# Three attention stages with paired heads: two row tiles per score, one ring of double banks, unrolled rounds

### Which function is being tuned?

```python
# x: (8, 512, 128); h = 16 heads, dh = 8
x = x + 0.5 * ffn(layernorm(x))     # inside: attention, then a mixture of experts
x = x + attn(layernorm(x))          # q and k turned by rope
x = x + 0.5 * ffn(layernorm(x))
# each attention:
scores = einsum('bqhd,bkhd->bhqk', q, k) / sqrt(dh)
ctx    = einsum('bhqk,bkhd->bqhd', softmax(scores), v)
```

### What does the change do?

Heads are paired. A pair's two heads lie in rows 0 to 63 and 64 to 127 of the stacks, 48 rows of products each, and three rows of maxima against ones. A score step issues two matmuls, one per half of the rows, each into its own bank of a double bank. VectorE takes the maxima of both in one instruction of 1,024 columns. Keys and queries take turns in one ring of three double banks, apply-V has two banks, the transposed maxima go through the second of these, and all rounds are unrolled. Features of q and k are permuted: GpSimd permutes the weights once, the stores to DRAM write the parts apart, and the stack loads read longer runs.

```diff
-        self.q_stack = [sb(f"q_stack{i}", [P, HEADS, SEQ], BF16) for i in range(2)]
-        self.k_stack = [sb(f"k_stack{i}", [P, HEADS, SEQ], BF16) for i in range(2)]
+        self.q_stack = [sb(f"q_stack{i}", [P, PAIRS, SEQ], BF16) for i in range(2)]
+        self.k_stack = [sb(f"k_stack{i}", [P, PAIRS, SEQ], BF16) for i in range(2)]
...
-        self.q_dram = dram("q_dram", [BATCH, HEADS, DH, PARTS, SEQ], BF16)
+        self.q_dram = dram("q_dram", [BATCH, PARTS, P, SEQ], BF16)
...
+def permute_weights(k, pool, permuted):
+
+    for i, w in enumerate([k.w_qkv[:, 0:D], k.w_qkv[:, D:2 * D]]):
+        pool.tensor_copy(k.w_qk[:, i, :].rearrange("i (f c q) -> i f c q", f=2, q=PAIRS // 2),
+                         w.rearrange("i (f q c) -> i f c q", f=2, q=PAIRS // 2)).then_inc(permuted, 1)
+    for i in range(4):
+        pool.tensor_copy(k.a_qk[:, i, :].rearrange("i (f c q) -> i f c q", f=2, q=PAIRS // 2),
+                         k.a_w[:, i, :].rearrange("i (f q c) -> i f c q", f=2, q=PAIRS // 2)
+                         ).then_inc(permuted, 1)
+    pool.wait_ge(permuted, 6)
...
-def clear_stacks(k, i, cleared, pool):
-    pool.memset(k.q_stack[i][:].bitcast(F32), 0.0).then_inc(cleared, 1)
-    pool.memset(k.k_stack[i][:].bitcast(F32), 0.0).then_inc(cleared, 1)
...
+def set_ones(k, i, cleared, pool):
+    for m in range(2):
+        pool.memset(k.k_stack[i][m * ROW_TILE + 32:(m + 1) * ROW_TILE, :, :], 1.0).then_inc(cleared, 1)
...
-        for s, i in enumerate(slots):
-            sp.dma_start(stack[par][s * DH:(s + 1) * DH, h, :],
-                         parts[b, h, :, i].rearrange("h d t -> d h t")).then_inc(sem, 16)
+        for slot, n, i in ((0, 3, 0), (3, 2, 1), (5, 1, 2)):
+            sp.dma_start(k.q_stack[par][rows(slot, n), pairs, :],
+                         q[i].unsqueeze(0).to_broadcast([n, DH, PAIRS // 2 * SEQ])).then_inc(sem, 16)
+            sp.dma_start(k.k_stack[par][rows(slot, n), pairs, :], kk[0:n]).then_inc(sem, 16)
...
+    ring_order = []
+    for step in range(BATCH * UNITS + LAG):
+        if step >= LAG:
+            ring_order.append(("keys", step - LAG))
+        if step < BATCH * UNITS:
+            ring_order.append(("queries", step))
+    ring_place = {tile: n for n, tile in enumerate(ring_order)}
...
-        ps_q = pb("ps_q", [P, RING, SEQ])
-        ps_k = pb("ps_k", [P, 2, 2, SEQ])
-        ps_o = pb("ps_o", [P, SEQ])
+        ring = pb("ring", [P, 3, 2, SEQ])
+        ps_o = pb("ps_o", [P, 2, SEQ])
...
+                await_ring("queries", r * UNITS + n)
+                out = ring_slot("queries", r * UNITS + n)
+                for m in range(2):
+                    last = pe.matmul(out[:, m], k.q_stack[r % 2][rows_of(m, MAX_ROW), pair, t * P:(t + 1) * P],
+                                     k.k_stack[r % 2][rows_of(m, MAX_ROW), pair, :], start=True, stop=True)
+                last.then_inc(q_scored, 1)
...
+                await_ring("keys", b * UNITS + v)
+                out = ring_slot("keys", b * UNITS + v)
+                for m in range(2):
+                    rows = rows_of(m, MAX_ROW + PARTS)
+                    last = pe.matmul(out[:, m], k.k_stack[b % 2][rows, pair, kt * P:(kt + 1) * P],
+                                     k.q_stack[b % 2][rows, pair, :], start=True, stop=True)
...
+            for r in range(BATCH + 1):
+                for w, two in units_of(r):
+                    if two and two[0] < BATCH:
+                        score_keys(*two)
+                    if r < BATCH:
+                        score_queries(r, w)
                     if two:
+                        n = two[0] * BLOCKS + two[1] - PV_LAG
+                        if 0 <= n < BATCH * BLOCKS:
+                            apply_v(*divmod(n, BLOCKS))
...
-                        dve.tensor_reduce(maxes[:, n:n + 1], ps_q[:, unit_of(n) % RING], AX.X,
+                        half, c = divmod(w, TILES_Q // 2)
+                        dve.wait_ge(q_scored, UNITS * r + w + 1)
+                        dve.tensor_reduce(by_pair[:, half, :, c], ring_slot("queries", r * UNITS + w), AX.X,
                                           ALU.max).then_inc(q_maxed, 1)
```

More of the change, by code:

```diff
@@ L488, in _ @@
             if rope:
-                sp.dma_start(table[:], k.a["rope"].rearrange("s p t -> p s t")).then_inc(t_loaded, 16)
+                for f in range(2):
+                    for s in range(2):
+                        sp.dma_start(table[f * P // 2:(f + 1) * P // 2, s],
+                                     by_member(k.a["rope"][s])[f]).then_inc(t_loaded, 16)
             for n, (b, s) in enumerate(items):
                 when_split(sp, n)
-                sp.dma_start((k.q_dram, k.k_dram)[s][b].rearrange("h d i t -> (h d) i t"),
+                sp.dma_start((k.q_dram, k.k_dram)[s][b].rearrange("i p t -> p i t"),
                              part[:, n % SLOTS]).then_inc(stored[n % SLOTS], 16)
@@ L713, in attend, with ring_slot, units_of, load_stack @@
         block = ctx.enter_context(nc.Block())
[L715 to L740, removed]
+        def ring_slot(kind, n):
+            return ring[:, ring_place[kind, n] % 3]
+        def units_of(r):
+            for w in range(UNITS):
+                yield w, divmod(r * UNITS + w - LAG, UNITS) if r * UNITS + w >= LAG else None
+        def load_stack(sp, b, half):
+            load_parts(k, sp, b, b % 2, half, loaded[half])
+        def load_max(sp, b, half):
             sp.wait_ge(m_split, 2 * b + half + 1)
             for i in range(PARTS):
-                sp.dma_start(k.q_stack[par][MAX_ROW + i:MAX_ROW + i + 1, half * HALF:(half + 1) * HALF, :],
-                             m_part[:, half, i, :]).then_inc(m_loaded[half], 16)
+                for m in range(2):
+                    at = m * ROW_TILE + MAX_ROW + i
+                    sp.dma_start(k.q_stack[b % 2][at:at + 1, half * PAIRS // 2:(half + 1) * PAIRS // 2, :],
+                                 m_part[m * HM // 2:(m + 1) * HM // 2, half, i, :]
+                                 ).then_inc(m_loaded[half], 16)
         o_rows = k.o_dram.rearrange("(g c) (j t) -> j g c t", g=4, j=GROUPS)[:, :, 0:VW, :]
@@ L823, in _ @@
         def _(pe):
[L824 to L835, removed]
@@ L849, in turn_maxes, with await_ring, rows_of @@
-            def turn_maxes(count, half, more):
-                pe.wait_ge(q_maxed, MAXES * count - (0 if half else HM) + (2 if more else 0))
-                pe.transpose(ps_q[0:HM, TURN[half] % RING, 0:P], maxes[:, half * HM:(half + 1) * HM],
+            def await_ring(kind, n):
+                place = ring_place[kind, n]
+                if place >= 3:
+                    before, m = ring_order[place - 3]
+                    pe.wait_ge(exp_done if before == "keys" else q_maxed, m + 1)
+            def rows_of(m, n):
+                return slice(m * ROW_TILE, m * ROW_TILE + n)
@@ new lines, in score_queries @@
+            def score_queries(r, n):
+                pair, t = divmod(n, TPB)
+                if n == 0:
+                    pe.wait_ge(loaded[0], 16 * STACK_LOADS * (r + 1))
+                if n == TILES_Q // 2:
+                    pe.wait_ge(loaded[1], 16 * STACK_LOADS * (r + 1))
+                await_ring("queries", r * UNITS + n)
+                out = ring_slot("queries", r * UNITS + n)
+                for m in range(2):
+                    last = pe.matmul(out[:, m], k.q_stack[r % 2][rows_of(m, MAX_ROW), pair, t * P:(t + 1) * P],
+                                     k.k_stack[r % 2][rows_of(m, MAX_ROW), pair, :], start=True, stop=True)
+                last.then_inc(q_scored, 1)
@@ L854, in turn_maxes, with score_keys @@
+            def turn_maxes(b, half):
+                pe.wait_ge(q_maxed, UNITS * b + UNITS // 2 * (half + 1))
+                moved = GROUPS * (b - 1) + 2 if half == 0 else GROUPS * b
+                if moved > 0:
+                    pe.wait_ge(o_moved, moved)
+                pe.transpose(ps_o[0:HM, 1, 0:P], maxes[:, half * HM:(half + 1) * HM],
                              k.ident[:]).then_inc(m_turned, 1)
-            def score_keys(b2, par, v):
-                j, half, g = v // 8, v % 8 // 4, v % 4
-                head = 4 * j + g
+            def score_keys(b, v):
+                j, kt, two = v // 8, v % 8 // 2, v % 2
+                pair = 2 * j + two
@@ L860, in score_keys @@
                 if v == 0:
-                    pe.wait_ge(m_loaded[0], 16 * PARTS * b2 + 16 * PARTS)
+                    pe.wait_ge(m_loaded[0], 16 * 2 * PARTS * (b + 1))
                 if v == UNITS // 2:
[L863 to L867, removed]
-                    last = pe.matmul(ps_k[:, v % 2, i], k.k_stack[par][:, head, kt * P:(kt + 1) * P],
-                                     k.q_stack[par][:, head, :], start=True, stop=True)
@@ new lines, in score_keys, with apply_v @@
+                await_ring("keys", b * UNITS + v)
+                out = ring_slot("keys", b * UNITS + v)
+                for m in range(2):
```

(111 more changed lines are left out.)

206 lines of the change are left out of this document (75 added, 131 removed).

### What did one profiled run look like?

The page is one execution under the profiler, slowest core; times in us unless marked ns, Lnnn a source line. Parts: engine busy times, 40 slices in busy tenths (PEclk is TensorE's granted clock), DMA queues, the critical chain, the costliest instruction groups (busy, mean ns, idle before and its releaser), DMA issues. The chain is left out here.

```text
span 2011.3 us, 35175 instructions
## 1 busy us (share of the span) xinstructions
PE 1714.8 (85%) x11904; PEld 717.2 (36%) x11904; DVE 1430.8 (71%) x2665; ACT 1132.9 (56%) x1538; POOL 431.0 (21%) x469
## 2 busy tenths in 40 slices
PE   1599999999588957699999999259999999958895
PEld 1222222222366954122222223222222222236794
DVE  7898878885462237888888883689887888546223
ACT  6347767777433424267767776434776777742342
POOL 5510000000145544300000000250000000014554
PEclk9879999999779987699999999587999999967997
DMA  6532322320002641623222211063322232001265
GB/s 194 193 62 56 59 54 58 59 51 20 17 30 77 217 135 76 159 42 57 58 58 57 57 41 25 11 199 58 61 55 52 57 60 49 20 17 42 76 213 170
DMA packets 121113, 153.40 MB, mean 76 GB/s; under 512 B 26843, under 2 KB 93291, under 8 KB 120098
## 3 DMA queue, kind: packets, MB, share of 16 engines
q1 hardware_dynamic: 115970, 142.91, 29.4%
q0 software_dynamic: 4992, 8.45, 1.2%
HBM read 99.78 MB, written 52.15 MB: 76 GB/s over the span
## 5 line engine op out<-in xcount | busy, mean ns | idle before, releaser
L950 DVE TENSOR_REDUCE maxes<-f_att_ps_q 128x1 f32<-128x512 f32 x1024 | 677.2, 688 | 97.3 <-PE f_att_ps_q L846 93.8
L1001 ACT ACTIVATE f_att_probs<-f_att_ps_k 128x1024 f32<-128x1024 f32 x512 | 522.6, 1022 | 214.6 <-PE f_att_ps_k L868 211.7
L846 PE MATMUL f_att_ps_q<-k_stack,q_stack 96*128 96x512 bf16 x1024 | 404.6, 409 | 28.1 <-PEq L1500 26.2
L950 DVE TENSOR_REDUCE maxes<-a_att_ps_q 128x1 f32<-128x512 f32 x512 | 338.7, 688 | 46.1 <-PE a_att_ps_q L846 44.2
L885 PE MATMUL f_att_ps_o<-f_att_probs,v 128*9 128x256 f32 x4096 | 318.6, 383 | 6.0 <-ACT f_att_o_sb L977 3.6
L1001 ACT ACTIVATE a_att_probs<-a_att_ps_k 128x1024 f32<-128x1024 f32 x256 | 261.2, 1022 | 105.9 <-PE a_att_ps_k L868 104.4
L868 PE MATMUL f_att_ps_k<-q_stack,k_stack 128*128 128x512 bf16 x1024 | 310.7, 385 | 4.8 <-issue 4.8
L846 PE MATMUL a_att_ps_q<-k_stack,q_stack 96*128 96x512 bf16 x512 | 201.8, 408 | 17.5 <-PEq L443 16.5
L846 PEld LDWEIGHTS f_att_ps_q<-k_stack,q_stack 96*128 96x128 bf16 x1024 | 99.4, 98 | 314.0 <-DVE maxes L950 188.5
L885 PE MATMUL a_att_ps_o<-a_att_probs,v 128*9 128x256 f32 x2048 | 158.4, 382 | 2.4 <-ACT a_att_o_sb L977 1.8
L868 PE MATMUL a_att_ps_k<-q_stack,k_stack 128*128 128x512 bf16 x512 | 155.2, 384 | 2.0 <-issue 2.0
(11 more groups left out here) (180 smaller groups left out, 1741.0 us busy)
## 6 DMA issues: line engine op xcount, KB each, us to landing
f_moe_weights<-in_mlp SPq DMA_DIRECT2D x46, 578.0 KB, 3.8
q_stack<-q_dram SPq DMA_DIRECT2D x288, 64.0 KB
k_stack<-k_dram SPq DMA_DIRECT2D x288, 64.0 KB
v<-v_dram SPq DMA_DIRECT2D x24, 288.0 KB, 2.9
q_dram<-f_proj_part SPq DMA_DIRECT2D x16, 384.0 KB, 2.4
k_dram<-f_proj_part SPq DMA_DIRECT2D x16, 384.0 KB, 2.4
sorted_dram<-zero SPq DMA_DIRECT2D x2, 2967.0 KB, 16.9
f_moe_rows_in<-sorted_dram SPq DMA_DIRECT2D x46, 129.0 KB, 2.1
```

Of the source, the lines that this page charges most:

```text
L846: pe.matmul(ps_q[:, u % RING], k.q_stack[par][0:MAX_ROW, h, t * P:(t + 1) * P], k.k_stack[par][0:MAX_ROW, h, :], start=True, stop=True).th ...
L950: dve.tensor_reduce(maxes[:, n:n + 1], ps_q[:, unit_of(n) % RING], AX.X, ALU.max).then_inc(q_maxed, 1)
L1001: act.activation(probs[:, v % 8], ps_k[:, v % 2], ACT.Exp, scale=SCALE).then_inc(exp_done, 1)
```

### How fast was the old version?

| | us |
|---|---|
| time, median of 3 runs | 2008.96 |
| lowest, highest | 2008.86, 2016.06 |
| profiled execution, span | 2011.3 |
| TensorE busy | 1714.8 (85%) |
| VectorE busy | 1430.8 (71%) |
| ScalarE busy | 1132.9 (56%) |
| GpSimd busy | 431.0 (21%) |

### Faster or slower?

Change in run time: -4.2%.

| | before | after |
|---|---|---|
| time, median | 2010.7 us | 1927.1 us |
| ratio, 95% interval | | 0.9577, 0.956 to 0.9594 |
| profiled execution, span | 2011.3 us | 1925.4 us |

The kernel became 84 us faster; 164 us were forecast, and the time lies above the forecast range. The page of the kernel after the change begins with these busy times, and the clock row shows dips inside the attentions that were not there before.

The account below looks back on a forecast made before the run. The prediction took VectorE's maxima and the scores they wait for to bound the kernel. From 2,009 us it took 176 us saved in the steps and gave back 12 us: 1,845 us, range 1,812 to 1,912 us.

Parts of the forecast that it names:

- VectorE and the score it waits for set the pace: Steps of the three attentions: VectorE's maxima and idle time before them make 1.51 us a step; ScalarE needs 1.02 us.
- My sum of issue, about 1.3 us a step: TensorE's step: score matmuls and apply-V hold roughly 1.3 us of issue, before any overlap of the row tiles.
- The joined maximum takes off 124 us: VectorE's maxima: one of 1,024 columns costs 1,214 ns against 1,376 ns for two, saving 124 us over 768 steps.
- the sum of 176 us: Saving forecast in the three attentions: steps of 1.28 us make 983 us instead of 1,159.3 us.
- TensorE's step gets shorter when the row tiles run at once: TensorE's issue in a step: falls from roughly 1.3 us to about 0.9 us if both row tiles run at once.
- Idle time falls from 0.19 to 0.07 us a step: VectorE's wait before maxima: shrinks through lighter TensorE load and a score written one tile ahead; ScalarE's copy keeps some.
- 12 us given back for weights, stores and instruction loads: Outside the step saving: 12 us added for permuting weights, shorter packets in the projection's stores and straight-line instruction loads.
- The way to end slower, row tiles that don't overlap: No overlap, and the shared ring chains VectorE behind ScalarE: 1.58 us a step, about 2,063 us; slower had chance 0.05.

### Why half of the forecast gain came, and from where

**The cause of the gain: the two row tiles.** The change took the kernel from 2010.7 to 1927.1 us. With two heads' scores at once a pair of matmuls takes 0.39 us, as long as one; an undisturbed step fell from 1.51 to 1.22 us. With each score pair computed twice, so that TensorE's score work was back at its old length while ring, order and joined maximum stayed, the kernel took 2014.7 us, 1.0004 times the kernel before. So it is shown that the gain doesn't come without the row tiles' saving. Whether they would give it without the new ring and order was not tried. These by themselves gave nothing that could be measured. With the maxima's rows in GpSimd's queue besides, they gave 17 us (1995.8 us, a ratio of 0.9917, 0.9886 to 0.9947).

**The cause of the shortfall: rows of maxima that wait in SyncE's queue.** The keys scores need the second half's maxima seven steps after these are transposed (turned). Seven steps of 1.51 us are 10.6 us; seven of 1.22 us are 8.5 us. The chain from the turn to TensorE's start with the landed rows took 12.2 us after the change (930.3 to 942.5 us in the second attention). The chain had also grown. Before the change the last load of maxima had been issued 4.8 us after the turn; with 1.8 us, the median from issue to landing, that makes about 6.6 us, an estimate. Two things in the rows made it longer: six loads of maxima instead of three (3.7 us of issue instead of 1.8 us), and loads of sums and numerators, ahead of them in the queue, that started 2.1 us after the turn instead of 2.6 us before it. The latter isn't a matter of faster steps alone: with doubled scores, and so steps of the old length, the loads of sums still started 5.6 us after the issue of the last store of outputs, against 3.5 us before the change and 6.3 us after it. The stores stand right behind twelve stack loads, whose issue takes 7.3 us in the new layout and took 4.1 us in the old; that the stack loads delay them was not tested. From the second batch of that attention on, the first of the second half's loads was issued 5.1 to 8.0 us after the turn; before the change it was 2.5 to 3.4 us.

With the maxima's rows loaded through GpSimd's queue in three loads, and the reciprocal of the sums four steps later, the kernel took 1788.5 us, 139 us less than the changed kernel. Three loads alone gave 30 us (1896.8 us) and the later reciprocal alone nothing (1928.3 us). Moving the loads forward in SyncE's own queue, with the later reciprocal, gave 28 us and made the other half's rows late (1899.6 us). From the run with three loads to that with GpSimd's queue and the later reciprocal it is 108 us. What was saved is a place in an in-order queue with waits in it; whether the order of issue or that of the transfers behind it counts for more was not separated. The Trainium skill, in "DMA: Bandwidth & Descriptors", section "Issuing engines are not separate DMA queues", says that starting transfers from several engines saves only the sequencer's time, which is usually small beside the transfer. Here the other queue was worth far more than that, by these 108 us, and the measurement decides.

**The clock made it worse.** After its waits TensorE's granted clock fell from 1.00 to 0.50, and a step then took 1.94 us. In the round shown the fall began behind a gap of 1.53 us, in which VectorE waited for the loads of sums, and the clock stayed at 0.50 through the 2.79 us of waiting for rows. With the late reciprocal and nothing else changed, the clock over 200 us of the second attention was 0.94 and the kernel took 1928.3 us; with the wait for rows filled with throw-away matmuls besides, it was 0.99 (0.96 and 0.99 in the other two attentions) and the kernel took 1902.5 us. So this share is about 26 us. The Trainium skill's page "TensorE: Matmul & The Clock Gate", section "HAM oscillation — how this bites in real kernels", names idle gaps of TensorE behind DMA waits as what brings the half clock into real kernels. The trace agrees: the clock fell to 0.50 around such waits.

Now the steps of the prediction, one by one.

- *"VectorE and the score it waits for set the pace."* Half right. The score did; VectorE didn't. The old step of 1.51 us is TensorE's: before the change it was busy for 100.00 of 100 us at full clock (900 to 1000 us), and with doubled scores and the maxima's rows in GpSimd's queue again for 100.00 of 100 us, in steps of 1.52 us. My sum of issue, about 1.3 us a step, was put together from increments between merged rows and came out too low: with doubled scores keys scores, query scores and apply-V start 0.44, 0.53 and 0.55 us apart, 1.52 us in all.
- *The joined maximum takes off 124 us.* The duration was right (1,214 ns forecast, 1,220 measured), the worth was wrong. It was set against two lone maxima of 688 ns, 1.38 us, while the old step held only 1.32 us of VectorE's busy time (1,015.9 us over 768 steps). So in the sum of 176 us the joined maximum stands for 84 us, and the idle time for the other 92. It was worth less still: two maxima without a wait between them take 1.23 us. With only the joined maximum undone the kernel took 1928.7 us against 1927.1 us, no difference. Much of what this term claimed came all the same: in that run with single maxima, where scores come in pairs and in time, VectorE's busy time is 941.5 us against 1,015.9 us before the change, and 910.4 us with joined ones.
- *TensorE's step gets shorter when the row tiles run at once.* Right, and with its saving taken away the whole gain went (2014.7 us). The forecast 0.9 us a step doesn't show by itself, since VectorE's 1.22 us sets the undisturbed steps. At half clock TensorE was busy throughout and a step took 1.94 us; half of that, 0.97 us, is an estimate of its step at full clock.
- *Idle time falls from 0.19 to 0.07 us a step.* This is the step that failed. It was 0.17 us before the maxima and 0.06 us more before the reciprocal: 178.3 us in all against about 54 forecast, an excess of 124 us. With the rows of maxima loaded through GpSimd's queue and the later reciprocal the idle time was 53.3 us, so the excess is the wait for these rows and for the sums beside them, with the half clock that follows it. I looked for the remaining wait at ScalarE, and there it was small: ten undisturbed steps took 12.16 us in spite of a copy among them. I named no wait for the maxima's rows, though the diff doubled their loads. The excess is larger than the 82 us by which the forecast missed, as VectorE's busy time came out 19 us under the forecast, the 12 us below were not seen, and 10 us of waiting before the reciprocal had been left out of the time before.
- *12 us given back for weights, stores and instruction loads.* Not seen: the first query score starts at 89.8 us instead of 95.0 us, and the stretches between and behind the attentions differ by less than 2 us.
- *The way to end slower, row tiles that don't overlap.* Didn't happen, and half of its mechanism is real: taking the saving away brought back 2014.7 us, with steps of about 1.5 us. The 1.58 us and 2,063 us that it added for a ring that chains VectorE behind ScalarE didn't show.

The page "TensorEngine Tiling (Array Packing)" of the Trainium skill says, under "PSUM Bottleneck", that tiling speeds up TensorE but not what empties PSUM, which may then be the limit. In the undisturbed stretches it is so: VectorE's maxima, which empty the banks of the query scores, fill ten steps without a pause, 12.16 us.

### What carries over to other kernels?

When an engine's steps get shorter, list every chain that has to finish within a fixed number of steps, and compare its length in microseconds with the new steps: here 12.2 us had to fit into 8.5 us. Ask also whether the change makes the chain itself longer: here it had been about 6.6 us. An in-order queue that mixes urgent small loads with bulk work that waits is such a chain, and here moving the small ones forward in it made something else late, while a queue of their own took most of the wait away. Before an instruction is joined with its neighbour for speed, look at a run of them without waits in the trace: its total over its count is what one costs, not its duration.

### What did the runs show of the hardware?

- Maxima of 512 columns in PSUM last 682 to 688 ns each but follow each other every 0.615 us; joined to 1,024 columns, every 1.22 us. By these numbers joining saves 1%.
- Two matmuls of 48 or 51 rows by 512 columns in two row tiles, into two banks, took 0.39 us together; four took 0.60 us.
- In the round shown TensorE stood for 1.53 us before 938.12 us and for 2.79 us before 942.50 us. Its granted clock was 1.00 from 935 to 938 us, 0.68 over the next 2 us, 0.50 from 940 to 946 us, 0.51 to 949 us and 1.00 after that; TensorE had been busy without a pause from 943 to 949 us.
- Through GpSimd's queue three small loads were issued in 1.78 us, the same as through SyncE's before the change (1.78 to 1.89 us in the second attention).
